# Routed results scattered to token order inside the routed loop, and read back by plain loads

## Chip, cores and metric

One NeuronCore of one Trainium2 chip runs the whole program in one launch. The metric is the device time of one execution in microseconds. TensorE is called PE, VectorE DVE, ScalarE ACT, GpSimd POOL and SyncE SP, as in the profile.

## The reference

A token block of 2048 rows of 256 goes through four residual steps. The change touches the second, a mixture of experts:

```python
x = x + L0_xattn(layernorm(x), ctx)     # attention
x = x + L0_ffn(layernorm(x))            # mixture of experts: this change
x = x + L1_xattn(layernorm(x), ctx)     # cross attention both ways
x = x + L1_ffn(layernorm(x))            # mixture of experts

def L0_ffn(x):                          # 8 routed experts, 2 shared experts
    out = sum(ffn(x, shared[i]) for i in range(2))
    rw, sel = top_k(x @ router.T + bias, 2); rw = softmax(rw)
    # each token adds rw[0]*ffn(x, expert[sel[0]]) + rw[1]*ffn(x, expert[sel[1]])
# ffn(x) = (silu(x @ w1.T) * (x @ w3.T)) @ w2.T, hidden width 512
```

With the inputs of the reference the eight experts are chosen 1002, 313, 991, 954, 396, 98, 6 and 336 times (4096 in all).

## The kernel before

Products are made in three PE passes of high and low parts (`mm3`, lines 74 to 78). The mixture of experts is a chain of three blocks. Every block ends with a barrier of all engines; the instructions of the next block start behind it.

1. First block of `experts` (line 536): the first shared expert on PE, and beside it the routing. It gives each of the 4096 (token, choice) pairs a slot. Slots are grouped by expert in tiles of `RT` = 256 rows, `NR` = 23 tiles; a tile that an expert does not fill is padded. `pos` holds the slot of each pair, `lists` the token of each slot, 0 for padding. `lists` is made by matmuls of one-hot rows (`list_rows`) and one copy out of PSUM (`lists_known`, line 722).
2. Second block of `experts` (line 823), the routed loop: for each tile, PE computes `hidden` and `result`, SP loads the next expert's weights (three loads of 512 KB per tile), POOL gathers the token rows of tile j + 4 by two indirect DMAs of 128 rows (`gather`, line 465) from `token_rows`. DVE copies the result of a tile into one of two buffers `ys` (line 896), then POOL stores it, 256 rows in slot order, with one DMA to `routed_results` (line 846), issues the gathers, waits until the store has landed and counts up `ysf` (lines 850, 851). DVE's copy for tile j waits for `ysf` of tile j - 2. With the counts above 20 tiles hold rows; tiles 20, 21 and 22 are padding alone.
3. `closing_expert` (line 179): the second shared expert in four parts of 512 tokens (b = 0 to 3), each with four pieces (c = 0 to 3). PE's order for a piece is `hidden(b, c)` (12 matmuls of 512 columns) and a `result` of the piece two back (12 of 256 columns). ACT makes `silu` (line 255) as soon as a `hidden` is done, DVE `gated` and `lo`. POOL brings the routed results into token order by 32 indirect gathers of 128 rows (`gather`, line 225), eight for each part b, three parts at once and the fourth after `inverse(0)`. DVE adds them to `X` (`add_routed`, line 311, one half at c = 2 and one at c = 3), and adds the shared expert's result (`add_result`) a part later. SP loads six weights of the next phase, 256 KB each, at the start of the block; ACT and DVE split the first of them (`next_weight`) at the start of part 1.

Between two blocks POOL clears the semaphores that the block before gave back (`sems`, line 113).

Of the kernel before, what the change touches and what calls it, by code (L numbers as in the profile page):

```python
# [34 lines left out]
NR = (2 * S + E * (RT - 1)) // RT  # L35

# [44 lines left out]
def build(nc, A, out):  # L81
    top = ExitStack()
    with top:
# [95 lines left out]
        def closing_expert(raw, w_hi, w_lo, XT_hi, XT_lo, w12, pos, rows_out, first_back, second_back, raw_loaded, Wt_hi, Wt_lo):  # L179
# [6 lines left out]
            with ExitStack() as ctx:  # L186
# [28 lines left out]

                @blk.sync
                def _(sp):
                    for k, name in enumerate(("L1_xattn_Wq_cT", "L1_xattn_Wk_cT", "L1_xattn_Wv_cT", "L1_xattn_Wq_sT",
                                              "L1_xattn_Wk_sT", "L1_xattn_Wv_sT")):
                        sp.dma_start(raw[:, k * DC * D:(k + 1) * DC * D].rearrange("p (c n) -> p c n", c=DC),  # L220
                                     A[name].rearrange("(c p) n -> p c n", p=P)).then_inc(raw_loaded[k], 16)

                @blk.gpsimd
                def _(pool):
                    def gather(b):
                        for i in range(b * TB, (b + 1) * TB):
# [70 lines left out]
                def _(dve):  # L297
# [13 lines left out]
                    def add_routed(b, h):  # L311

                        dve.wait_ge(gathered[b], 16 * 2 * TB)
# [107 lines left out]
        def experts(raw, loads, w_hi, w_lo, XT_hi, XT_lo, Fx, LG, w12, pos, table):  # L421
# [7 lines left out]
            NL = RB * (NR + 1)  # L429
            assert NR == 2 * NP + 1 and E * RT >= S  # L430
            rows_in = nc.dram_tensor("token_rows", (S, D), F32, kind="Internal").ap()
            rows_out = nc.dram_tensor("routed_results", (NR * RT, D), F32, kind="Internal").ap()
# [14 lines left out]
            with ExitStack() as outer:  # L447
                xr = sb(outer, "rxr", [P, 2, RB, D])
                x_hi, x_lo = split_pair(outer, "rx", [P, 2, DC, RT])
                lists = sb(outer, "lists", [P, NL], mybir.dt.uint32)  # L450
# [48 lines left out]
                with ExitStack() as ctx:  # L499
# [3 lines left out]
                    NI = NT * E + E * E + NR * E + P + NL + NT  # L503
# [4 lines left out]
                    def constant(n):  # L508
# [3 lines left out]
                        constant(n) for n in (NT * E, E * E, NR * E, P, NL, NT))  # L512
# [7 lines left out]
                    lane_u = sb(ctx, "lane_u", [P, 2 * NT], mybir.dt.uint32)  # L520
# [20 lines left out]
                    def one_hot(eng, k, i):  # L541
                        m = k * NT + i
                        eng.tensor_scalar(hot_r[k][:, i, :], lane, row[:, m:m + 1], None, ALU.is_equal).then_inc(hots[k], 1)
                        eng.tensor_scalar(hot_c[k][:, i, :], chunk, base[:, m:m + 1], ids[:, i:i + 1], ALU.is_equal,
                                          ALU.mult).then_inc(hots[k], 1)
# [12 lines left out]
                    def _(pool):  # L558
# [8 lines left out]
                        pool.iota(ids_i, pattern=[[P, NT]], base=0, channel_multiplier=1).then_inc(made, 1)  # L567
# [50 lines left out]
                    def _(dve):  # L618
# [70 lines left out]
                        def places():  # L689
                            first, end = tiles_b[:, 8:8 + E], tiles_b[:, 9:9 + E]  # L690
                            link(dve.tensor_tensor(scan_b[:, 8:, :], scan_a[:, 8:, :], within, ALU.add))
                            link(dve.scalar_tensor_tensor(out=slot[:, :, :], in0=first.unsqueeze(1).to_broadcast([P, NT, E]),
                                                          scalar=float(RT), in1=scan_b[:, 8:, :], op0=ALU.mult, op1=ALU.add))
                            for k, oh in enumerate((oh1, oh2)):
                                link(dve.tensor_tensor(t3[:, :, :], oh[:, :, :], slot[:, :, :], ALU.mult))
                                link(dve.reduce_sum(posf[:, k * NT:(k + 1) * NT], t3[:, :, :], AX))
                            link(dve.tensor_copy(pos[:, :, :].rearrange("p k i -> p (k i)"), posf[:, :]))
                            link(dve.tensor_scalar(lane_u[:, :], pos[:, :, :].rearrange("p k i -> p (k i)"), P - 1, None,
                                                   ALU.bitwise_and))
                            link(dve.tensor_copy(row[:, :], lane_u[:, :]))  # L700
                            dve.tensor_tensor(base[:, :], posf[:, :], row[:, :], ALU.subtract).then_inc(placed, 1)
# [114 lines left out]
                with ExitStack() as ctx:  # L816
# [23 lines left out]
                    def _(pool):  # L840
# [40 lines left out]
                    def _(dve):  # L881
# [11 lines left out]
                        def results(j, par):  # L893
                            dve.wait_ge(yd, j + 1)
                            dve.wait_ge(ysf, j + 1)
                            dve.tensor_copy(ys[:, par, :].rearrange("p (t d) -> p t d", d=D),
                                            wide[:, 0:512 * RB].rearrange("p (t n) -> p t n", n=512)[:, :, 0:D]).then_inc(ye, 1)

                        def tile(j, par, half, first):
# [4 lines left out]
                            if not first:  # L904
                                results(j - 1, 1 - par)
# [9 lines left out]
                        results(NR - 1, 0)  # L915
# [46 lines left out]
            return rows_out  # L962
# [1437 lines left out]
        with ExitStack() as ph:  # L2400
            w12 = sb(ph, "w12", [P, 2, NT])
            pos = sb(ph, "pos", [P, 2, NT], mybir.dt.uint32)
# [203 lines left out]
            rows_out = experts(shared_raw, loaded, w_hi, w_lo, XT_hi, XT_lo, Fx, LG, w12, pos, table)  # L2606
            rows_f = sb(ph, "rows_f", [P, NC * D])
            raw_loaded = sems(ph, "wq_c_loaded wk_c_loaded wv_c_loaded wq_s_loaded wk_s_loaded wv_s_loaded")
            closing_expert(shared_raw, w_hi[:, 1, :], w_lo[:, 1, :], XT_hi, XT_lo, w12, pos, rows_out, Fx, rows_f, raw_loaded,
# [35 lines left out]
```

## Time and profile before

| | |
|---|---|
| median of 3 runs | 1141.46 us (1141.2 to 1142.94) |
| the profiled execution | 1142.67 us |
| its span, first to last instruction | 1140.9 us |
| mean granted PE clock | 0.957 |
| PE, DVE, ACT, POOL busy | 91%, 62%, 45%, 34% of the span |
| routed loop, from PE's first matmul to its last | 320.6 to 530.1 us |
| closing expert, from PE's first matmul to the next phase's first | 539.6 to 634.1 us |

In a timeline a row has the start in us, the duration in us, the engine and line, the operation, what it writes and reads with shapes, how many instructions are merged, and in brackets the idle time of the engine before it and what ended it; "issue" means that nothing in the profile accounts for it, "remote" that no engine's record does, "PEq" a barrier. A row of the windows view has the stretch, its length, then the busy us and number of instructions of PE, PE weight loads, DVE, ACT and POOL, the granted PE clock (1.00 is 2.4 GHz, 0.50 is 1.2 GHz), the busy share of the DMA engines and GB/s. The view of one tile's instructions gives their duration in ns as least/median/most, and the DMA view the size of one transfer in KB and the median us from issue to landing. The page's groups give a group's busy us and mean ns of one, then idle time before them.

### The profile page before, as it was taken

How to read it: one execution, taken by the hardware profiler on the slowest of the kernel's cores; microseconds unless marked ns; L12 is line 12 of the kernel's file. 1: busy time of each engine (PE TensorE's matmuls, PEld its weight loads, DVE VectorE, ACT ScalarE, POOL GpSimd, SP SyncE). 2: the span in 40 equal slices, each digit the busy share in tenths (PEclk: the TensorE clock that was granted, in tenths of full speed). 3: DMA queues.
4: the chain of work that ended last, by engine and by line, in shares of the span. 5: the costliest groups of instructions: out<-in, count | busy, mean ns of one | idle time of the engine just before them, and what ended most of it. 6: DMA issues, size and time to landing. Idle time of an engine off the chain costs nothing. (4 is left out here: it accounts for less than half of the span.)

```text
span 1140.9 us, 19929 instructions
## 1 busy us (share of the span) xinstructions
PE 1034.3 (91%) x7208; PEld 955.9 (84%) x7208; DVE 710.9 (62%) x1690; ACT 517.8 (45%) x1086; POOL 386.4 (34%) x632
## 2 busy tenths in 40 slices
PE   2789999769989999996889999999999999999983
PEld 2678899658889999995678779999999899999983
DVE  4546777546668888884257655555445666776662
ACT  3435666433356667663134543333343544444441
POOL 2021554523432333220731110000003767767640
PEclk9899999969999999998779999999999999999995
DMA  6010000021067777883410330000000111011000
GB/s 210 20 56 1 1 1 1 1 74 56 5 200 231 231 240 239 231 230 108 140 42 10 94 102 1 20 1 1 1 1 10 20 29 28 20 29 29 19 11 10
DMA packets 56732, 78.56 MB, mean 69 GB/s; under 512 B 5393, under 2 KB 37265, under 8 KB 56657
## 3 DMA queue, kind: packets, MB, share of 16 engines
q1 hardware_dynamic: 37376, 50.03, 14.6%
q0 software_dynamic: 16304, 24.91, 7.9%
q10 hardware_dynamic: 2976, 2.63, 0.7%
q8 instruction: 45, 0.74, 0.3%
q14 instruction: 31, 0.25, 0.1%
HBM read 62.61 MB, written 14.94 MB: 68 GB/s over the span
## 5 line engine op out<-in xcount | busy, mean ns | idle before, releaser
L76 PE MATMUL bank<-V_hi,XT_lo 128*128 128x256 f32 x416 | 123.6, 297 | 1.2 <-DVE XT_lo L2153 1.2
L2153 DVE TENSOR_TENSOR XT_lo<-bank,XT_lo 128x512 fp32r<-128x512 f32 x116 | 73.3, 634 | 76.8 <-ACT XT_lo L1846 76.1
L1846 ACT ACTIVATE XT_lo<-bank 128x512 fp32r<-128x512 f32 x116 | 63.8, 552 | 118.7 <-PE bank L1605 118.0
L78 PE MATMUL bank<-V_hi,XT_lo 128*128 128x256 f32 x416 | 117.2, 282 | 0.0
L77 PE MATMUL bank<-V_lo,XT_lo 128*128 128x256 f32 x416 | 116.8, 281 | 0.0
L76 PE MATMUL bank<-rx_hi,expert_w_hi 128*128 128x256 f32 x368 | 106.0, 288 | 2.6 <-PEq L920 2.6
L78 PE MATMUL bank<-rx_hi,expert_w_lo 128*128 128x256 f32 x368 | 104.2, 283 | 0.0
L77 PE MATMUL bank<-rx_lo,expert_w_hi 128*128 128x256 f32 x368 | 104.1, 283 | 0.0
L2158 DVE TENSOR_REDUCE part<-wide 128x1 f32<-128x402 f32 (+1 forms) x116 | 72.5, 625 | 38.6 <-PE wide L78 36.6
L480 DVE TENSOR_TENSOR expert_w_lo<-sraw,expert_w_hi 128x1024 fp32r<-128x1024 f32 x72 | 88.0, 1222 | 11.9 <-ACT expert_w_hi L476 11.8
L76 PE MATMUL wide<-expert_w_hi,XT_hi 128*128 128x402 f32 (+1 forms) x232 | 91.4, 394 | 3.4 <-issue 2.4
L78 PE MATMUL wide<-expert_w_hi,XT_hi 128*128 128x402 f32 (+1 forms) x232 | 85.6, 369 | 0.0
L77 PE MATMUL wide<-expert_w_lo,XT_hi 128*128 128x402 f32 (+1 forms) x232 | 85.5, 369 | 0.0
L76 PE MATMUL bank<-XT_hi,expert_w_hi 128*128 128x512 f32 x160 | 67.0, 418 | 20.1 <-PEq L816 9.5
L76 PEld LDWEIGHTS bank<-V_hi,XT_lo 128*128 128x128 f32 x416 | 78.3, 188 | 4.6 <-DVE XT_lo L2153 2.9
L77 PEld LDWEIGHTS bank<-V_lo,XT_lo 128*128 128x128 f32 x416 | 78.9, 190 | 0.4
L78 PEld LDWEIGHTS bank<-V_hi,XT_lo 128*128 128x128 f32 x416 | 78.1, 188 | 0.0
L476 ACT ACTIVATE expert_w_hi<-sraw 128x1024 fp32r<-128x1024 f32 x72 | 75.6, 1050 | 2.1 <-DMA sraw<-w1T 1.5
L76 PEld LDWEIGHTS bank<-rx_hi,expert_w_hi 128*128 128x128 f32 x368 | 70.3, 191 | 2.7 <-issue 2.7
L78 PEld LDWEIGHTS bank<-rx_hi,expert_w_lo 128*128 128x128 f32 x368 | 70.4, 191 | 0.0
L77 PEld LDWEIGHTS bank<-rx_lo,expert_w_hi 128*128 128x128 f32 x368 | 70.2, 191 | 0.0
L77 PE MATMUL bank<-XT_lo,expert_w_hi 128*128 128x512 f32 x160 | 66.7, 417 | 0.4
(442 smaller groups left out, 3259.6 us busy)
## 6 DMA issues: line engine op xcount, KB each, us to landing
sraw<-w1T SPq DMA_DIRECT2D x25, 512.0 KB, 3.7
sraw<-w3T SPq DMA_DIRECT2D x25, 512.0 KB, 4.6
sraw<-w2T SPq DMA_DIRECT2D x25, 512.0 KB, 5.6
routed_results<-rys POOLq DMA_DIRECT2D x23, 256.0 KB
XT_hi<-queries POOLq DMA_DIRECT2D x16, 256.0 KB, 3.3
X<-x ACTq DMA_DIRECT2D x4, 512.0 KB, 12.1
token_rows<-Fx SPq DMA_DIRECT2D x4, 512.0 KB, 4.8
out<-X SPq DMA_DIRECT2D x16, 128.0 KB, 1.7
```

Source lines behind the costliest of these rows:

```text
L76: pe.matmul(out, wh, xh, start=first, stop=False)
L77: pe.matmul(out, wh, xl, start=False, stop=False)
L78: return pe.matmul(out, wl, xh, start=False, stop=last)
L476: act.activation(w_hi[:, par, piece(k)], raw[:, piece(k)], ACT.Copy).then_inc(whi, 1)
L480: dve.tensor_tensor(w_lo[:, par, piece(k)], raw[:, piece(k)], w_hi[:, par, piece(k)].bitcast(F32), ALU.subtract).then_inc(split_done[k], 1)
L1846: act.activation(weights(g, nk, 0), transposed(g, nk), ACT.Copy).then_inc(sem["high"], 1)
L2153: dve.tensor_tensor(weights(g, nk, 1), transposed(g, nk), weights(g, nk, 0).bitcast(F32), ALU.subtract).then_inc(sem["low"], 1)
L2158: dve.reduce_max(part[:, g:g + 1], in_wide(g, n), AX).then_inc(sem["chain"], 1)
```

## The change

The pairs get a new list. `back_lists` holds for each slot 1 + k * 2048 + token (k is the choice), and 0 for padding; `lists` is computed from it. In the routed loop POOL no longer stores a tile with one plain DMA: it scatters it with two indirect DMAs of 128 rows (`scatter_back`) to `results_by_token`, an array of 1 + 4096 rows in token order whose row 0 takes the padding. A scatter waits until the one before it has landed. The two gathers of tile j + 4 stand between the two scatters of tile j. The loop on POOL ends with tile 21; the result of tile 22 is copied by DVE into the weight staging buffer `raw`, and POOL scatters it in `closing_expert`, ahead of `inverse`.

In `closing_expert` the 32 indirect gathers are gone. SP waits for all 46 scatters, then issues nine plain loads of the rows (four parts of 1 MB, `load_back`), then the six weight loads. DVE's `add_routed` moves: its first half from c = 2 to c = 3 and its second half to c = 0 of the next part; part 3 keeps its places.

```diff
+NL = RT // P * (NR + 1)
@@ closing_expert
+                def load_back(sp, b):
+                    def load(dst, k, i, n):
+                        r = 1 + k * S + i * P
+                        sp.dma_start(dst.rearrange("p (i d) -> p i d", d=D),
+                                     rows_back[r:r + n * P, :].rearrange("(i p) d -> p i d", p=P)).then_inc(gathered[b], 16)
+                    i, n = b * TB, TB
+                    load(first_back[:, i * D:(i + n) * D], 0, i, n)
+                    n = min(n, NC - i)
+                    load(second_back[:, i * D:(i + n) * D], 1, i, n)
+                    if n < TB:
+                        load(rest[:, 0:(TB - n) * D], 1, i + n, TB - n)
                 @blk.sync
                 def _(sp):
+                    sp.wait_ge(stored_results, 16 * RT // P * NR)
+                    for b in range(NB):
+                        load_back(sp, b)
                     for k, name in enumerate(("L1_xattn_Wq_cT", ...
...
-                    def gather(b):
-                        for i in range(b * TB, (b + 1) * TB):
-                            for k in range(2):
-                                pool.indirect_dma_start(back(k, i), None, rows_out[:, :],
-                                                        bass.IndirectOffsetOnAxis(ap=pos[:, k, i:i + 1], axis=0))\
-                                    .then_inc(gathered[b], 16)
...
+                    for t in range(RT // P):
+                        scatter_back(pool, NR - 1, t, raw[:, 0:RT // P * D], rows_back, back_lists)
                     for b in range(NB - 1):
-                        gather(b)
-                    inverse(0)
-                    gather(NB - 1)
-                    for b in range(1, NB - 1):
                         inverse(b)
...
+                            if b and c == 0:
+                                add_routed(b - 1, 1)
...
-                            if c >= 2:
+                            if b == NB - 1 and c >= 2:
                                 add_routed(b, c - 2)
+                            elif b < NB - 1 and c == 3:
+                                add_routed(b, 0)
...
+        def scatter_back(pool, j, t, src, rows_back, back_lists):
+            n = RT // P * j + t
+            if n:
+                pool.wait_ge(stored_results, 16 * n)
+            pool.indirect_dma_start(rows_back[:, :], bass.IndirectOffsetOnAxis(ap=back_lists[:, n:n + 1], axis=0),
+                                    src[:, t * D:(t + 1) * D], None).then_inc(stored_results, 16)
@@ experts
+                            link(dve.tensor_scalar(list_u[:, :], spare[:, 0:NL], float(S - 1), None, ALU.add))
-                            dve.tensor_copy(lists[:, :], spare[:, 0:NL]).then_inc(listed, 1)
+                            dve.tensor_copy(back_lists[:, :], spare[:, 0:NL])
+                            dve.tensor_scalar(lists[:, :], list_u[:, :], S - 1, None, ALU.bitwise_and).then_inc(listed, 1)
...
-                        for j in range(NR):
+                        for j in range(NR - 1):
+                            if j:
+                                pool.wait_ge(stored_results, 16 * RB * j)
+                                pool.sem_inc(ysf, 1)
                             pool.wait_ge(ye, j + 1 + 1)
-                            pool.dma_start(rows_out[j * RT:(j + 1) * RT, :].rearrange("(t p) d -> p t d", p=P),
-                                           ys[:, j % 2, :].rearrange("p (t d) -> p t d", d=D)).then_inc(stored_results, 16)
+                            scatter_back(pool, j, 0, ys[:, j % 2, :], rows_back, back_lists)
                             if j + 4 <= NR:
                                 gather(pool, j + 4)
-                            pool.wait_ge(stored_results, 16 * (j + 1))
-                            pool.sem_inc(ysf, 1)
+                            scatter_back(pool, j, 1, ys[:, j % 2, :], rows_back, back_lists)
+                        pool.wait_ge(stored_results, 16 * RB * (NR - 1))
+                        pool.sem_inc(ysf, 1)
...
-                        results(NR - 1, 0)
+                        results(NR - 1, raw[:, 0:RB * D])
```

## Rows read from the trace of the kernel before

**Rows 1.** The page: PE's share, and the group of weight splits on DVE.
```profile
PE 1034.3 (91%) x7208; PEld 955.9 (84%) x7208; DVE 710.9 (62%) x1690; ACT 517.8 (45%) x1086; POOL 386.4 (34%) x632
...
L480 DVE TENSOR_TENSOR expert_w_lo<-sraw,expert_w_hi 128x1024 fp32r<-128x1024 f32 x72 | 88.0, 1222 | 11.9 <-ACT expert_w_hi L476 11.8
```
**Rows 2.** Windows: twenty tiles' worth of the routed loop, and a stretch of the closing expert.
```profile
345.00:505.00 160.00, 160.00 (x1366) 160.00 (x1365) 138.18 (x234) 109.64 (x216) 48.15 (x54) 1.00 0.80 235
...
560.00:570.00 10.00, 6.12 (x18) 3.54 (x18) 2.39 (x6) 0.00 (x0) 7.70 (x8) 0.59 0.36 104
```
**Rows 3.** Timeline of POOL in the routed loop: the stores of two tiles in succession.
```profile
505.46 0.75 POOL L846 DMA_DIRECT2D routed_results<-rys  x1 [5.63 <-DVE rys L896]
...
514.39 0.76 POOL L846 DMA_DIRECT2D routed_results<-rys  x1 [5.64 <-DVE rys L896]
```
**Rows 4.** Instructions on tile rxr: the gathers of the routed loop.
```profile
L470 POOL DMA_INDIRECT rxr<-token_rows,lists x48: 942/964/1450, 311.1 to 507.8; - x48
```
**Rows 5.** Timeline of all engines from the routed loop's end into the closing expert.
```profile
530.13 0.69 DVE L896 COPY rys<-wide 128x512 f32<-128x512 f32 x1 [1.06 <-PE wide L78]
531.12 0.71 POOL L846 DMA_DIRECT2D routed_results<-rys  x1 [7.09 <-DVE rys L896]
539.51 0.38 SPq L220 DMA_DIRECT2D sraw<-L_xattn_Wq_cT  x1
539.57 0.77 PE L76 MATMUL bank<-XT_hi,expert_w_hi 128*128 128x512 f32 x1 [9.48 <-PEq L816]
...
541.74 1.02 POOL L228 DMA_INDIRECT Fx<-routed_results,pos  x1 [9.90 <-issue]
```
**Rows 6.** Windows: the last store's data, the silence behind it, and loads at the start.
```profile
532.50:533.00 0.50, 0.00 (x0) 0.00 (x0) 0.00 (x0) 0.00 (x0) 0.00 (x0) 0.50 1.04 360
533.50:534.00 0.50, 0.00 (x0) 0.00 (x0) 0.00 (x0) 0.00 (x0) 0.00 (x0) 0.50 0.00 0
...
541.50:542.00 0.50, 0.50 (x3) 0.40 (x2) 0.00 (x0) 0.00 (x0) 0.26 (x1) 0.50 1.03 354
```
**Rows 7.** Timeline: DVE's last of the closing expert, PE's first behind it.
```profile
632.36 1.42 DVE L327 TENSOR_TENSOR X<-X,wide 128x256 f32<-128x256 f32 x4
...
634.09 0.48 PE L76 MATMUL bank<-XT_hi,expert_w_hi 128*128 128x512 f32 x1 [1.77 <-PEq L186]
```
**Rows 8.** Timeline of ACT: silu of pieces (0,2), (0,3), (1,0), (1,2) and (1,3).
```profile
550.61 0.60 ACT L255 ACTIVATE s1sil<-bank 128x512 f32<-128x512 f32 x1 [1.69 <-PE bank L78]
...
558.80 0.60 ACT L255 ACTIVATE s1sil<-bank 128x512 f32<-128x512 f32 x1 [7.08 <-remote]
...
575.71 0.60 ACT L255 ACTIVATE s1sil<-bank 128x512 f32<-128x512 f32 x1 [15.79 <-remote]
...
584.31 0.60 ACT L255 ACTIVATE s1sil<-bank 128x512 f32<-128x512 f32 x1 [5.96 <-PE bank L78]
...
588.54 0.60 ACT L255 ACTIVATE s1sil<-bank 128x512 f32<-128x512 f32 x1 [3.11 <-PE bank L78]
```
**Rows 9.** Timeline of PE in the closing expert: two of its idle stretches.
```profile
571.41 0.59 PE L76 MATMUL bank<-XT_hi,expert_w_hi 128*128 128x512 f32 x1 [1.57 <-issue]
...
603.78 0.38 PE L76 MATMUL wide<-expert_w_hi,s1g_hi 128*128 128x256 f32 x1 [1.71 <-DVE X L327]
```
**Rows 10.** Timelines of POOL and DVE: gathers of the closing expert, and DVE's wait.
```profile
550.84 0.94 POOL L228 DMA_INDIRECT rows_f<-routed_results,pos  x1 [0.30 <-issue]
...
571.49 0.94 POOL L228 DMA_INDIRECT rows_f<-routed_results,pos  x1 [0.30 <-issue]
...
554.34 0.88 DVE L319 SCALAR_TENSOR_TENSOR X<-Fx,w,X 128x256 f32<-128x256 f32 x2 [1.74 <-DMA rows_f<-routed_results,pos]
```
**Rows 11.** The DMA view: a plain store that POOL issues in the next phase.
```profile
queries<-expert_w_lo POOLq DMA_DIRECT2D x2, 512.0 KB, 5.0
```
**Rows 12.** Windows in the routed loop while a gather of padding alone moves.
```profile
511.00:512.00 1.00, 1.00 (x11) 1.00 (x10) 1.00 (x3) 0.46 (x1) 0.00 (x0) 1.00 1.07 75
```
**Rows 13.** Timeline of DVE: the lists leave PSUM.
```profile
310.01 0.20 DVE L724 CAST lists<-wide 128x48 uint32<-128x48 f32 x1
```

More of the change, by code:

```diff
@@ L177, in request_shared, with closing_expert @@
             return loaded
-        def closing_expert(raw, w_hi, w_lo, XT_hi, XT_lo, w12, pos, rows_out, first_back, second_back, raw_loaded, Wt_hi, Wt_lo):
+        def closing_expert(raw, w_hi, w_lo, XT_hi, XT_lo, w12, back_lists, rows_back, first_back, second_back, raw_loaded, Wt_hi, Wt_lo):
             tag = "s1"
@@ L311, in add_routed @@
                     def add_routed(b, h):
-                        dve.wait_ge(gathered[b], 16 * 2 * TB)
+                        dve.wait_ge(gathered[b], 16 * (2 if (b + 1) * TB <= NC else 3))
                         for k in range(2):
@@ L419, in _, with experts @@
                     result(NB - 1, FC - 1)
-        def experts(raw, loads, w_hi, w_lo, XT_hi, XT_lo, Fx, LG, w12, pos, table):
+        def scatter_back(pool, j, t, src, rows_back, back_lists):
[4 more added lines that the diff above has]
+                                    src[:, t * D:(t + 1) * D], None).then_inc(stored_results, 16)
+        def experts(raw, loads, w_hi, w_lo, XT_hi, XT_lo, Fx, LG, w12, lists, back_lists, table):
             NB, FC, TB = S // 512, F // P, 4
@@ L502, in experts @@
                     g_hi, g_lo = split_pair(ctx, "s0g", [P, FC, 512])
-                    NI = NT * E + E * E + NR * E + P + NL + NT
+                    NI = NT * E + E * E + NR * E + P + NL + 2 * NT
                     ints = sb(ctx, "ints", [P, NI], I32)
@@ L511, in experts @@
                     (rank_i, rank), (lim_i, lim), (tl_i, tl), (lane_i, lane), (chunk_i, chunk), (ids_i, ids) = (
-                        constant(n) for n in (NT * E, E * E, NR * E, P, NL, NT))
+                        constant(n) for n in (NT * E, E * E, NR * E, P, NL, 2 * NT))
                     rank, lim, tl = (t.rearrange("p (i e) -> p i e", e=E) for t in (rank, lim, tl))
@@ L519, in experts @@
                     posf, row, base = (sb(ctx, n, [P, 2 * NT]) for n in ("posf", "row", "base"))
-                    lane_u = sb(ctx, "lane_u", [P, 2 * NT], mybir.dt.uint32)
+                    pos_u, lane_u = (sb(ctx, n, [P, 2 * NT], mybir.dt.uint32) for n in ("pos_u", "lane_u"))
+                    list_u = sb(ctx, "list_u", [P, NL], mybir.dt.uint32)
                     count_e = sb(ctx, "count_e", [P, E])
@@ L543, in one_hot @@
                         eng.tensor_scalar(hot_r[k][:, i, :], lane, row[:, m:m + 1], None, ALU.is_equal).then_inc(hots[k], 1)
-                        eng.tensor_scalar(hot_c[k][:, i, :], chunk, base[:, m:m + 1], ids[:, i:i + 1], ALU.is_equal,
+                        eng.tensor_scalar(hot_c[k][:, i, :], chunk, base[:, m:m + 1], ids[:, m:m + 1], ALU.is_equal,
                                           ALU.mult).then_inc(hots[k], 1)
@@ L566, in _ @@
                         pool.iota(chunk_i, pattern=[[P, NL]], base=0, channel_multiplier=0).then_inc(made, 1)
-                        pool.iota(ids_i, pattern=[[P, NT]], base=0, channel_multiplier=1).then_inc(made, 1)
+                        pool.iota(ids_i.rearrange("p (k i) -> p k i", k=2), pattern=[[S, 2], [P, NT]], base=1,
+                                  channel_multiplier=1).then_inc(made, 1)
                         pool.wait_ge(made, 6)
@@ L696, in places @@
                                 link(dve.reduce_sum(posf[:, k * NT:(k + 1) * NT], t3[:, :, :], AX))
-                            link(dve.tensor_copy(pos[:, :, :].rearrange("p k i -> p (k i)"), posf[:, :]))
-                            link(dve.tensor_scalar(lane_u[:, :], pos[:, :, :].rearrange("p k i -> p (k i)"), P - 1, None,
-                                                   ALU.bitwise_and))
+                            link(dve.tensor_copy(pos_u[:, :], posf[:, :]))
+                            link(dve.tensor_scalar(lane_u[:, :], pos_u[:, :], P - 1, None, ALU.bitwise_and))
                             link(dve.tensor_copy(row[:, :], lane_u[:, :]))
@@ L891, in lo, with results @@
                                               ALU.subtract).then_inc(glo, 1)
-                        def results(j, par):
+                        def results(j, dst):
                             dve.wait_ge(yd, j + 1)
                             dve.wait_ge(ysf, j + 1)
-                            dve.tensor_copy(ys[:, par, :].rearrange("p (t d) -> p t d", d=D),
+                            dve.tensor_copy(dst.rearrange("p (t d) -> p t d", d=D),
                                             wide[:, 0:512 * RB].rearrange("p (t n) -> p t n", n=512)[:, :, 0:D]).then_inc(ye, 1)
@@ L904, in tile @@
                             if not first:
-                                results(j - 1, 1 - par)
+                                results(j - 1, ys[:, 1 - par, :])
                             split_low(dve, j + 1, 1 - par, 1)
@@ L961, in _ @@
                         result(NR - 1, 0, FC - 1)
-            return rows_out
+            return rows_back
         def ingest(tag, XT_hi, XT_lo, keep=None, statistics=True):
@@ L2401, in build @@
             w12 = sb(ph, "w12", [P, 2, NT])
-            pos = sb(ph, "pos", [P, 2, NT], mybir.dt.uint32)
+            lists, back_lists = (sb(ph, n, [P, NL], mybir.dt.uint32) for n in ("lists", "back_lists"))
             table = sb(ph, "table", [P, NR + 1], I32)
@@ L2605, in build @@
             assert 3 * DC * D <= 2 * W - DC * S
-            rows_out = experts(shared_raw, loaded, w_hi, w_lo, XT_hi, XT_lo, Fx, LG, w12, pos, table)
+            rows_back = experts(shared_raw, loaded, w_hi, w_lo, XT_hi, XT_lo, Fx, LG, w12, lists, back_lists, table)
             rows_f = sb(ph, "rows_f", [P, NC * D])
             raw_loaded = sems(ph, "wq_c_loaded wk_c_loaded wv_c_loaded wq_s_loaded wk_s_loaded wv_s_loaded")
-            closing_expert(shared_raw, w_hi[:, 1, :], w_lo[:, 1, :], XT_hi, XT_lo, w12, pos, rows_out, Fx, rows_f, raw_loaded,
+            closing_expert(shared_raw, w_hi[:, 1, :], w_lo[:, 1, :], XT_hi, XT_lo, w12, back_lists, rows_back, Fx, rows_f, raw_loaded,
                            Wt_hi, Wt_lo)
```

4 lines of the change are left out of this document (1 added, 3 removed).

## The prediction

> **What bounds the kernel now.** I read the page first, then the windows view cut by stage, then the timelines of single engines at the two places where the windows show PE below full work. PE is busy 91% of the span [rows 1], so the question is where it is not busy, or busy at half clock. In the routed loop there is nothing to win: from 345 to 505 us PE is busy all 160 us at clock 1.00 while POOL works 48 us [rows 2], and a tile comes every 8.93 us (505.46 to 514.39) [rows 3]. The 5.6 us that POOL waits for DVE in each tile [rows 3] is the room that the loop has for more POOL work.
>
> Two places lose time, and both lie where the change works. First, the block boundary. PE's last product is copied by DVE at 530.13 to 530.82, POOL issues the last store at 531.12, and then SP and PE start the next block only at 539.51 and 539.57; PE idles 9.48 us [rows 5]. The store's data has moved by 533.5, for 360 GB/s stand in the window up to 533.0 and none from 533.5 on [rows 6]. The other 6.0 us to 539.5 are shown as no engine's work; POOL's next row says 9.90 us of "issue" [rows 5]. At the following boundary, where POOL issued its last DMA some 35 us earlier, PE starts 0.31 us after DVE's last (632.36 + 1.42 = 633.78 to 634.09) [rows 7]. So the 6.0 us are a tail on POOL behind its DMAs, and not a price of the barrier.
>
> Second, the first half of the closing expert. An undisturbed piece takes 4.23 us from one silu to the next (584.31 to 588.54) [rows 8]. But silu (0,3) comes 8.19 us after (0,2), and (1,0) 16.91 us after (0,3); both waits end "remote", by no engine's record [rows 8]. In the same stretch PE is busy 6.12 of 10 us, at a granted clock of 0.59, with gaps that nothing explains (one of 1.57 us) [rows 2, 9]. All through it POOL issues indirect gathers, the last of the first batch at 571.49 [rows 10], and four us later the disturbance is over.
>
> **What goes: the 32 gathers of the closing expert.** From silu (0,2) at 550.61 five pieces to (1,3) would take 5 x 4.23 = 21.2 us and end at 571.8; it is 588.54 [rows 8]. That is 16.8 us. The second batch of eight gathers costs another 1.7 us, PE's idle time at 603.78 [rows 9]. How the gathers do it the trace does not say: DVE's wait for them is only 1.74 us [rows 10]. I take the whole 18.5 us as theirs because it starts and ends with them. The bounds are 1.7 us (DVE's own wait) and 18.5 us.
>
> **What moves: the last store.** The block now ends when DVE has copied tile 22 (530.8) and POOL is through with tile 21. POOL starts tile 21 where it does now, about 523.3 (one tile of 8.9 us after 514.39 [rows 3]). It scatters twice, each behind the landing of the one before. One trip is bounded below by the last store, 531.12 to 533.5, that is 2.4 us with nothing beside it [rows 5, 6], and from the nearest indirect transfer it is 3.5 us: the gather issued at 550.84 releases DVE at 554.34 [rows 10]. Two trips end at 528.1 to 530.3. Tile 21 is padding alone, so all its rows go to one row of memory. The nearest row for that is a gather of padding, which moved at 75 GB/s with the DMA engines at 1.07 [rows 12]; 128 KB at 75 GB/s are 1.7 us where 354 GB/s [rows 6] would take 0.4, so up to 1.3 us more for each, and 532.9 at the latest. With the same tail of 6.0 us the barrier opens at 534.1 to 538.9 instead of 539.5. I take 536.5, a gain of 3.0 us. The ends are 0 (the tail grows with the number of POOL's DMAs, 88 instead of 67) and 8.4 (no tail, as in [rows 7]: 531.1). PE starts on half clock either way, as now at 541.5 [rows 6].
>
> **What is added to the loop: two scatters for a store.** POOL's chain for a tile is scatter, two gathers under its trip, scatter, landing. An issue takes 0.96 us [rows 4]. The gathers end at 0.96 x 3 + 0.3 x 2 = 3.5 us, the same as one trip, so the second scatter goes at about 3.8 and lands at 7.3 us. The period is 8.93, so 1.6 us are left, and I cost the loop at nothing. What hides it is PE's 8.93 us a tile; `ysf` and the two `ys` buffers let single tiles run over. Behind POOL's waits stand the gathers for tile j + 4, which have three tiles of time. The DMA bytes stay as they are. If the cover is gone, each microsecond over costs some 20 us (next part). Padded tiles add up to 2 x 1.3 us, but those that are padding alone are the last three.
>
> **What is added elsewhere.** The routing has two more DVE operations of 128x48 ahead of the first gather; one takes 0.20 us [rows 13]. With the turn of a semaphore I take 0.3 us, from 0 (hidden by PE's work) to 0.6. In the closing expert, let PE start at T. POOL first clears semaphores, as now to T + 2.2 (541.74) [rows 5]. Two trips of 2.4 to 3.5 end at T + 7.0 to 9.2. SP then issues nine loads; the first 1 MB at 354 GB/s [rows 6] takes 3.0 us plus 2.4 of a trip, so it is there at T + 12.4 to 14.6. DVE wants it behind `gated(0,3)`, at T + 11.0 (550.61 - 539.57) + 4.2 + 1.3 = T + 16.5: no wait. The six weight loads stand behind 4 MB: 4.25 MB take 12.6 us, so `next_weight(0)` can run at T + 22 to 24. ACT reaches it at T + 11.0 + 2 x 4.2 + 1.2 = T + 20.6, so `silu(1,1)`, due at T + 23.7, starts up to 1 us late. PE has `result(0,3)` and `hidden(1,2)` in hand for about that long. I take 0.5 us, from 0 to 5 (trips of 5.0 us, [rows 11]). DVE's moved `add_routed` takes 1.7 us at c = 0, where it has that free within the piece's 4.23 us: nothing.
>
> **Sum.** -16.8 - 1.7 - 3.0 + 0.3 + 0.5 = -20.7 us against the span of 1140.9: 1120.2. The profiled execution took 1142.67, 1.8 us more than its span, and lies 1.2 above the median of 1141.46; from the median the sum gives 1120.8, say **1121 us**.
>
> **A rule against it.** DMAs that POOL issues showed no stall by DVE in the loop: 48 gathers took 942 to 1450 ns, median 964 [rows 4], beside a DVE that is busy 138 of 160 us [rows 2]. The Trainium skill, SBUF — State Buffer, section "SBUF: two separate sides", says that POOL cannot write its descriptors while a two-port operation of DVE holds the port that they share. As a mechanism here: each scatter's issue would wait for one weight split of 1.22 us [rows 1], the chain of 7.3 grows by 2.4 to 9.7 us, 0.8 us over the period, and twenty tiles make 16 us, that is 1137. By the rule that is the outcome; the rows above speak against it, so it gets 0.05.
>
> **The rivals.** (a) *The scatter chain becomes the loop's bound.* From 4.4 us a trip on, two trips and their waits fill the 8.93 us. For it: a POOL store in another phase needs 5.0 us [rows 11], though of four times the bytes, and the loop's DMA engines are 0.80 busy [rows 2]. At 5.0 us the chain is 10.2, 1.3 us over, and twenty tiles cost 26 us: 1147, slower than before. Chance 0.13, partly at smaller overruns (1130 to 1147). (b) *The stall of the closing expert is not the gathers'.* It may come with the entry into unrolled code, as PE's unexplained gaps allow; against it, the later half of the block has none of it once the gathers are through. If all 16.8 us stay: 1138; if half, 1129. Chance 0.15. (c) *The loads come late*, with trips of 5.0 us in the closing block: `next_weight(0)` holds ACT for 5 us: 1126. Chance 0.07.
>
> **How the numbers follow.** The forecast (1115 to 1126) has 0.60. The range takes in (b), (c), the rule and the milder part of (a): 1115 to 1138, which leaves out under 2 in 10. A difference of 0.2% (2.3 us) is about what a measurement of this kernel can tell from no change. Faster by more than that: 0.60 + 0.12 of (b) + 0.07 + 0.05 of (a) + 0.01 of the rule = 0.85. Within it: 0.06. Slower: 0.09, mostly (a).
>
> **What would show it.** In the routed loop of the changed kernel PE stays busy with a tile every 8.93 us, and POOL still waits for DVE ahead of each first scatter; if (a) holds, POOL's rows show no such wait and DVE's copy waits. The boundary's idle time of PE shrinks from 9.48 to about 6 us. In the closing expert silu (0,3) and (1,0) follow at 4.2 us with no "remote" wait, PE has no "issue" gaps, and PE's first matmul of the next phase comes 76 us after T, not 94.5. If those gaps stay with POOL silent, (b) is right. A late load would stand as ACT's wait for the first of the six weights.

## The result, and the profile after

The changed kernel takes 1156.6 us (median of ten, 1151.1 to 1164.0) where the kernel before takes 1143.55: a ratio of 1.0112, 95% interval 1.0082 to 1.0143. It is slower by 1.1%; the forecast was 1121 us. The execution that was profiled took 1147.4 us, less than any of the ten, so its rows show the lower end of the loss; here and below a ratio leaves out executions more than 1.5% above the quickest of their kernel, and a median does not. Its span is 1145.6 us, 4.7 more than before. Where the other executions lose some 9 us more, no trace of this kernel shows.

The page: the shares, and the group of the new scatters (busy, mean ns | idle before, releaser).

```profile
PE 1036.5 (90%) x7208; PEld 960.4 (84%) x7208; DVE 710.6 (62%) x1692; ACT 517.5 (45%) x1086; POOL 399.6 (35%) x623
...
L438 POOL DMA_INDIRECT results_by_token<-rys,back_lists x44 | 51.5, 1170 | 112.6 <-DMA results_by_token<-rys,back_lists 79.8
```

POOL waits 79.8 us for its own scatters to land. Before, it waited for DVE ahead of each store [rows 3]. Timeline of POOL in the loop (start, duration, idle time before it): the first scatter, one tile in the middle, and the end.

```profile
336.53 1.73 POOL L438 DMA_INDIRECT results_by_token<-rys,back_lists  x1 [8.88 <-DVE rys L920]
...
399.44 1.01 POOL L438 DMA_INDIRECT results_by_token<-rys,back_lists  x1 [3.30 <-DMA results_by_token<-rys,back_lists]
400.75 1.42 POOL L488 DMA_INDIRECT rxr<-token_rows,lists  x1 [0.30 <-issue]
402.47 0.96 POOL L488 DMA_INDIRECT rxr<-token_rows,lists  x1 [0.30 <-issue]
404.65 1.00 POOL L438 DMA_INDIRECT results_by_token<-rys,back_lists  x1 [1.22 <-DMA results_by_token<-rys,back_lists]
...
500.00 1.00 POOL L438 DMA_INDIRECT results_by_token<-rys,back_lists  x1 [4.02 <-DMA results_by_token<-rys,back_lists]
...
505.74 1.58 POOL L438 DMA_INDIRECT results_by_token<-rys,back_lists  x1 [1.92 <-DMA results_by_token<-rys,back_lists]
512.86 1.96 POOL L438 DMA_INDIRECT results_by_token<-rys,back_lists  x1 [5.55 <-DVE rys L920]
...
525.29 1.96 POOL L438 DMA_INDIRECT results_by_token<-rys,back_lists  x1 [5.31 <-DVE rys L920]
...
546.36 0.97 POOL L438 DMA_INDIRECT results_by_token<-rys,back_lists  x1 [3.03 <-DVE sraw L920]
549.80 0.97 POOL L438 DMA_INDIRECT results_by_token<-rys,back_lists  x1 [2.47 <-DMA results_by_token<-rys,back_lists]
```

From the first scatter, 336.53, to the first of tile 21, 546.36, POOL takes 9.99 us a tile on average, two trips of 5.0 each. The pace isn't even: 10.5 us for the first six tiles (336.53 to 399.44), 9.14 for the next eleven (to 500.00), 11.6 for the last four. DVE's copies of the results, in DVE's timeline (a split of weights among them):

```profile
335.56 0.69 DVE L920 COPY rys<-wide 128x512 f32<-128x512 f32 x1
...
390.43 0.69 DVE L920 COPY rys<-wide 128x512 f32<-128x512 f32 x1
...
499.88 0.68 DVE L920 COPY rys<-wide 128x512 f32<-128x512 f32 x1
...
512.13 0.69 DVE L920 COPY rys<-wide 128x512 f32<-128x512 f32 x1 [3.22 <-POOLq L868]
...
524.56 0.69 DVE L920 COPY rys<-wide 128x512 f32<-128x512 f32 x1 [2.16 <-POOLq L868]
525.17 1.22 DVE L498 TENSOR_TENSOR expert_w_lo<-sraw,expert_w_hi 128x1024 fp32r<-128x1024 f32 x1
...
536.38 0.69 DVE L920 COPY rys<-wide 128x512 f32<-128x512 f32 x1 [3.04 <-POOLq L868]
...
545.65 0.69 DVE L920 COPY sraw<-wide 128x512 f32<-128x512 f32 x1 [2.83 <-POOLq L868]
```

The first 18 periods average (499.88 - 335.56) / 18 = 9.13 us, against 8.93 [rows 3]. POOL's lag, from a copy to the first scatter of its tile, grows from 1.0 us (336.53 - 335.56) to 9.0 (399.44 - 390.43) in six tiles, which uses up the two `ys` buffers; up to tile 17 it then stays near 9, as POOL just keeps pace. The last four periods take 12.25, 12.43, 11.82 and 9.27 us: each copy waits for POOL's queue. The gathers that POOL issues in its tiles 16 to 19 fetch padding alone; in tile 20 it issues none.

The boundary and the closing expert, in the timelines of PE and ACT:

```profile
560.56 0.77 PE L77 MATMUL bank<-XT_hi,expert_w_hi 128*128 128x512 f32 x1 [16.71 <-PEq L837]
...
636.96 0.47 PE L77 MATMUL bank<-XT_hi,expert_w_hi 128*128 128x512 f32 x1 [1.77 <-PEq L187]
```
```profile
571.39 0.60 ACT L263 ACTIVATE s1sil<-bank 128x512 f32<-128x512 f32 x1 [1.69 <-PE bank L79]
...
575.62 0.60 ACT L263 ACTIVATE s1sil<-bank 128x512 f32<-128x512 f32 x1 [3.11 <-PE bank L79]
...
579.85 0.60 ACT L263 ACTIVATE s1sil<-bank 128x512 f32<-128x512 f32 x1 [3.12 <-PE bank L79]
...
584.87 0.63 ACT L280 ACTIVATE expert_w_hi<-sraw 128x512 fp32r<-128x512 f32 x1 [3.90 <-DMA sraw<-L_xattn_Wq_cT]
...
593.34 0.60 ACT L263 ACTIVATE s1sil<-bank 128x512 f32<-128x512 f32 x1 [3.90 <-PE bank L79]
```

Silu (0,2), (0,3) and (1,0) come 4.23 us apart with no "remote" wait [rows 8]. From PE's start to the next phase it is 636.96 - 560.56 = 76.4 us, where it was 634.09 - 539.57 = 94.5 [rows 5, 7]. The profiled sum against the kernel before: first copy +0.5 (335.56 for 335.04), 18 periods +3.8 (164.3 for 18 x 8.92), the last four +11.2 (45.8 for 34.6), copy to PE's start +5.5 (560.56 - 546.34 for 539.57 - 530.82), closing expert -18.1, all after it +1.8. That is +4.7.

### The profile page after: what moved, and what is told of

It reads as the page before. It is cut to its first block and busy times, and to the rows that moved or that the text cites. A ratio compares the mean times of both kernels' runs of the same rounds, so it can differ in the third digit from the quotient of the medians.

```text
span 1145.6 us, 19951 instructions
## 1 busy us (share of the span) xinstructions
PE 1036.5 (90%) x7208; PEld 960.4 (84%) x7208; DVE 710.6 (62%) x1692; ACT 517.5 (45%) x1086; POOL 399.6 (35%) x623
## 5 line engine op out<-in xcount | busy, mean ns | idle before, releaser
L438 POOL DMA_INDIRECT results_by_token<-rys,back_lists x44 | 51.5, 1170 | 112.6 <-DMA results_by_token<-rys,back_lists 79.8
L881 ACT ACTIVATE rsil<-bank 128x256 f32<-128x256 f32 x92 | 35.2, 383 | 82.7 <-PE bank L79 73.1
```

Of the source, the lines that this page charges most:

```text
L438: pool.indirect_dma_start(rows_back[:, :], bass.IndirectOffsetOnAxis(ap=back_lists[:, n:n + 1], axis=0), src[:, t * D:(t + 1) * D], None). ...
L881: act.activation(sil[:, c % 2, :], banks[c % 2][:, 0:RT], ACT.Silu).then_inc(sd, 1)
```

## The experiments

Theory 1 is that two round trips in series are the loop's chain. Its rivals are the single row that all padding is written to (2), the scatter as such (3), the gathers ahead of a scatter (4), their repeated row (5) and the weight loads beside it (8). Theories 6 and 7 concern PE's products and the boundary.

**spread_rows.** Distinct rows for padding in the scatters, in short (the array and the loads from it grow with them):

```
+pad = (spare == 0) * (chunk + ids[:, 0:1])
-back_lists = spare
+back_lists = spare + 48 * 128 - pad
```

> The changed kernel, but each padding slot of a scatter has a row of memory of its own (48 x 128 spare rows) in place of row 0. Two more DVE operations of 128x48 in the routing, under 0.5 us. Theory 1 (the chain of two round trips one behind the other is the bound, whatever the rows): the loop's first scatters stay some 10 us apart, the time stays at 1152 to 1160. Theory 2 (writes to one row stand in line): the trips fall below 4.4 us, tiles come every 8.9 us, PE's last product of the loop comes near 531 instead of 543.9, and the time falls to 1125 to 1135.

Its executions run from 1134.4 to 1169.4 us, with a median of 1152.9; the ratio is 1.0003 (0.9953 to 1.0052). POOL's timeline: the last scatter of the loop, and the second of the closing block.

```profile
558.28 0.97 POOL L438 DMA_INDIRECT results_by_token<-rys,back_lists  x1 [1.70 <-DMA results_by_token<-rys,back_lists]
...
573.14 0.97 POOL L438 DMA_INDIRECT results_by_token<-sraw,back_lists  x1 [1.70 <-DMA results_by_token<-sraw,back_lists]
```

The wait for a landing with nothing beside it is 1.70 us, 2.47 with one row (549.80 above): 0.8 us for a scatter that is all padding. But four of the last copies still stand 11.4 to 12.5 us apart and the loop's chain stays, at 10.4 us a tile in this execution. Theory 2 falls as the cause.

**no_wait_between.** The same, and the second scatter of a tile doesn't wait for the first:

```
-if n:
+if n and t == 0:
     pool.wait_ge(stored_results, 16 * n)
```

> The rows of spread_rows, and POOL no longer waits for the first scatter of a tile ahead of the second; it still waits for both ahead of the next tile. Theory 1: the chain is scatter, two gathers, scatter and one trip, 3.8 + 5.0 = 8.8 us, just under 8.93, so the loop comes back to 8.9 to 9.2 us a tile and the time to 1125 to 1135. Theory 2, or if the transfers themselves are short of bandwidth: as spread_rows.

1141.85 us, ratio 0.998 (0.9941 to 1.0019), by the ratio not told apart from spread_rows. Less than theory 1 promised: POOL still waits 75.5 us for landings, as the chain didn't become 8.8 us but 9.84 a tile. The second scatter, issued right behind two gathers, is the long one (5.5 us on average to the next scatter, for 4.2 of the first), as at 441.51 to 447.55:

```profile
441.51 1.00 POOL L438 DMA_INDIRECT results_by_token<-rys,back_lists  x1 [0.31 <-issue]
447.55 1.00 POOL L438 DMA_INDIRECT results_by_token<-rys,back_lists  x1 [5.04 <-issue]
```

**together.** As no_wait_between, with the two gathers behind both scatters:

```
 scatter_back(pool, j, 0, ...)
+scatter_back(pool, j, 1, ...)
 gather(pool, j + 4)
-scatter_back(pool, j, 1, ...)
```

> As no_wait_between, with the gathers behind both scatters of a tile. Theory 1: scatter, scatter and a trip are 1.3 + 5.0 = 6.3 us, POOL waits for DVE again ahead of each first scatter, tile period 8.93; PE's idle time at the boundary is 1 us of DVE's copy and the tail of some 7.2 us, 8.3 us in place of 16.7; time 1143.6 - 18.1 (closing expert) - 1.2 (boundary, 8.3 for 9.5) + 0.9 (lists) = 1125. If the loop's loss came from the bytes or from POOL's issues, it stays over 1140.

1127.8 us, ratio 0.9878 (0.9847 to 0.991), and its four executions lie within 1.7 us. The waits of POOL and of PE (total us, times, longest):

```profile
POOL results_by_token L438 <- DVE rys L925: 72.7, 22, 7.1
```
```profile
PE bank L77 <- PEq L842: 5.2, 1, 5.2
```

POOL waits for DVE again, and no landing holds it. The copies stand 9.12 us apart on average and 8.7 to 9.7 at the end. So POOL's chain was the cause of most of the loop's loss. Against no_wait_between only the order is new, and it is worth 14 us. Part of that is plain arithmetic: the second scatter goes 2.0 us after the first, where it went 4.2 after it.

**plain_halves.** The changed kernel's order and waits, with plain stores in place of scatters (the order by token is left out):

```
-pool.indirect_dma_start(rows_back[:, :], IndirectOffsetOnAxis(back_lists[:, n:n + 1], 0), src[...])
+pool.dma_start(rows_back[n * P:(n + 1) * P, :], src[...])
```

> The changed kernel with each scatter replaced by a plain store of the same 128 rows, in slot order, with the same waits; the closing expert reads the first 4096 slots, so the return to token order is left out. Theory 1: the trip of a POOL DMA under the loop's load is what counts and hardly differs: the loop stays over 9.3 us a tile and the time over 1140. Theory 3 (the scatter as an indirect write is slow): trips fall to 3 us or less, 8.93 us a tile, POOL waits for DVE again, and the time is 1125 to 1130.

1126.9 us, ratio 0.9865 (0.9829 to 0.9902). POOL's waits:

```profile
POOL results_by_token L438 <- DVE rys L919: 98.7, 21, 8.9
POOL results_by_token L438 <- DMA results_by_token<-rys: 23.4, 18, 4.6
```

Here theory 1 missed: two plain trips in series fit into the period, as the prediction had reckoned. A plain store's issue takes 0.58 us and its second goes 4.0 us after the first with both gathers between. It is the indirect write in this loop that doesn't fit.

**gathers_last.** The changed kernel with the order of together; all waits and row 0 stay:

```
 scatter_back(pool, j, 0, ...)
+scatter_back(pool, j, 1, ...)
 gather(pool, j + 4)
-scatter_back(pool, j, 1, ...)
```

> The changed kernel with one edit: POOL issues the two gathers for tile j + 4 behind the second scatter and not between the two. All waits are kept, and padding goes to row 0 as in the changed kernel. In the changed kernel's trace DVE's copies of the results stand 9.07 us apart over most of the loop and 12.2, 12.4, 11.8 and 9.3 us apart over the last four, where each pair of gathers fetches padding. Theory 4 (a scatter lands behind the gathers that POOL issued ahead of it on the same queue): the second trip falls from 5.0 to some 3.5 to 4 us, the last four periods fall to under 10 us, and the time to 1130 to 1142. If the scatter's trip is its own, nothing changes: 1150 to 1160.

1140.6 us, ratio 0.9971 (0.994 to 1.0002), 16 us less than the changed kernel by the medians, for a swapped line. The execution that was profiled took 1147.7 us, as long as the changed kernel's, so its trace shows only a part of this. The last copies come 9.5, 10.6, 10.1 and 8.4 us apart, as theory 4 says for the padding gathers. But over the whole loop POOL's cadence is (544.51 - 336.50) / 21 = 9.9 us a tile, hardly less than 9.99, and PE now waits for gathered rows, once for 5.2 us:

```profile
PE bank L514 <- DMA rxr<-token_rows,lists: 8.6, 4, 5.2
```

So the trace bears theory 4 out for the end of the loop and not for the rest of it. In the page all POOL transfers are on one queue, q0. The Trainium skill, DMA: Bandwidth & Descriptors, section "SWDGE vs HWDGE vs iDMA", states that only one software queue is allocated; the trace agrees.

**both_spread.** spread_rows, with distinct rows for the gathers' padding too:

```
-lists = (spare + S - 1) & (S - 1)
+lists = (spare + 48 * 128 + S - 1 - pad) & (S - 1)
```

> The rows of spread_rows, and the gathers' padding too takes 128 different rows in place of one row 128 times; the order and the waits are the changed kernel's. Theory 5 (the slow gathers of one repeated row hold the scatters behind them): the periods of 11.4 to 12.5 us at the end of the loop fall to 9.1 to 10, PE's last product of the loop comes 8 to 10 us earlier than in spread_rows, time 1140 to 1145. If the repeated row costs nothing, it stays as spread_rows, 1153, with runs from 1134 to 1169.

1135.4 us, ratio 0.9915 (0.9889 to 0.9941). DVE's copies at the end, and in POOL's timeline a second scatter and the first of the next tile:

```profile
510.05 0.69 DVE L926 COPY rys<-wide 128x512 f32<-128x512 f32 x1
...
519.12 0.69 DVE L926 COPY rys<-wide 128x512 f32<-128x512 f32 x1
```
```profile
514.49 1.00 POOL L438 DMA_INDIRECT results_by_token<-rys,back_lists  x1 [0.50 <-issue]
518.46 1.00 POOL L438 DMA_INDIRECT results_by_token<-rys,back_lists  x1 [2.98 <-DMA results_by_token<-rys,back_lists]
```

The last copies but one are 9.07 us apart, for 11.4 to 12.5 in spread_rows. A scatter behind a pair of padding gathers, from its issue to the next scatter's, takes 4.0 us here (514.49 to 518.46) and took 7.1, 6.6 and 6.1 in the changed kernel (505.74 to 512.86 the first). So theory 5 holds: reading one row 128 times [rows 12] costs the gather little that anyone waits for, and the scatter behind it much. Order and waits are the changed kernel's here, and POOL still takes (542.66 - 344.10) / 21 = 9.46 us a tile, 4.73 a trip.

**half_loads.** The changed kernel with half the bytes in SP's weight loads (the other half of each weight stays that of an earlier tile):

```
+c = (DC if k < 2 else FC) // (1 if first else 2)
-sp.dma_start(raw[:, piece(k)]..., A[w][ds(e, 1), :, :]...)
+sp.dma_start(raw[:, piece(k)]...[:, 0:c, :], A[w][ds(e, 1), 0:c * P, :]...)
```

> The changed kernel with SP's weight loads of tiles 1 to 22 cut to half their bytes (the first half of the rows of each matrix), so the experts' products use stale second halves; nothing else is changed, and padding is as in the changed kernel. Theory 8 (the weight loads, which keep the DMA engines 0.8 busy, make a scatter's trip 5.0 us in place of the 3.4 us that it takes in the empty closing block): the DMA share falls to about 0.45, trips in the first part of the loop to 3.5 to 4.2 us, POOL waits for DVE there ahead of each first scatter; the last four tiles with their padding gathers may stay slow; time 1135 to 1145. If the trip is set by the scatter itself or by the gathers beside it, trips stay at 5 us and the time at 1150 to 1160.

1131.9 us, ratio 0.9895 (0.9868 to 0.9923). The window of [rows 2], and POOL's waits:

```profile
345.00:505.00 160.00, 154.93 (x1285) 153.49 (x1285) 129.41 (x219) 102.04 (x203) 82.44 (x67) 1.00 0.49 138
```
```profile
POOL results_by_token L438 <- DMA results_by_token<-rys,back_lists: 44.3, 13, 4.6
POOL results_by_token L438 <- DVE rys L921: 43.3, 10, 8.8
```

The time falls by 25 us, but the trip hardly does: POOL's cadence is (533.5 - 334.1) / 21 = 9.5 us, or 4.75 a trip for 5.0. The load is a part of it, and the last tiles profit most (copies 8.0 to 10.3 us apart). Theory 8's size was wrong.

**before_retired.** The kernel before, with a drain on POOL after every fourth tile:

```
 pool.sem_inc(ysf, 1)
+if j % 4 == 3:
+    pool.drain()
```

> The kernel before with one edit: after every fourth tile of the routed loop POOL runs a drain, which waits for its own DMAs and retires them, in the time in which it waits for DVE. Theory 7 (the tail at the boundary is POOL retiring the DMAs that it issued in the block, about 0.08 us for each: 6.0 us for 67): only the DMAs since the last of these drains are left, the tail falls to under 1 us, PE's idle time at the boundary from 9.48 to 4 to 5 us, and the time by 5 us, ratio 0.9955. If the tail is a fixed price of the block's end, the boundary stays at 9.5 us and the time is the same.

1141.8 us, ratio 0.9967 (0.9942 to 0.9992). PE's timeline at the boundary, and in the closing expert:

```profile
532.33 0.77 PE L76 MATMUL bank<-XT_hi,expert_w_hi 128*128 128x512 f32 x1 [4.23 <-PEq L816]
...
569.90 0.58 PE L76 MATMUL wide<-expert_w_hi,s1g_hi 128*128 128x256 f32 x1 [12.70 <-DVE s1g_lo L308]
```

The boundary gives 5.25 us (9.48 to 4.23), and the copies stay 8.92 us apart: theory 7 holds. In this execution the closing expert, with its gathers, took 5 us more (631.49 - 532.33 = 99.2, was 94.5), and by the medians (1141.8 for 1144.3) only half of the gain reached the end. Why its stall grew is open.

**shifted.** The kernel of together, with an unused tile where the list stood before:

```
 x_hi, x_lo = split_pair(outer, "rx", [P, 2, DC, RT])
+sb(outer, "gap", [P, 48])
```

> As together, with one unused tile of 128x48 where the list stood in the kernel before, which moves the tiles behind it (rsil, rgate, rg, rys) by 192 bytes. In the kernel before a tile takes 8.92 us and in the others 9.07 or more; the 24 products of the second layer have a mean of 276 to 277 ns there and 283 to 285 in the changed kernel, the other 48 are alike. Theory 6 (where rg lies against the weights sets the pace of these products): 276 ns and 8.92 us a tile come back, 22 x 0.15 to 0.2 = 3.3 to 4.4 us less than together, 1123.5 to 1124.5. If the difference comes from POOL's extra work, the period stays at 9.07 to 9.12 and the time at 1127.8.

1127.7 us, ratio 0.9845 (0.9801 to 0.989): the time of together. The second layer's products, in the changed kernel and in shifted (mean ns behind the comma):

```profile
L78 PE MATMUL wide<-expert_w_lo,rg_hi 128*128 128x256 f32 x140 | 39.6, 283 | 0.0
L79 PE MATMUL wide<-expert_w_hi,rg_lo 128*128 128x256 f32 x140 | 39.6, 283 | 0.0
```
```profile
L79 PE MATMUL wide<-expert_w_hi,rg_lo 128*128 128x256 f32 x140 | 38.9, 278 | 0.0
L78 PE MATMUL wide<-expert_w_lo,rg_hi 128*128 128x256 f32 x140 | 38.7, 276 | 0.0
```

The products are quicker, yet tiles come 9.7 and 8.6 us apart by turns; what holds every other tile isn't settled (together has the same turns, 9.7 and 8.7).

**before_shifted.** The kernel before, with that tile ahead of `rx`; one execution:

```
+sb(outer, "gap", [P, 48])
 x_hi, x_lo = split_pair(outer, "rx", [P, 2, DC, RT])
```

> The kernel before with one unused tile of 128x48 ahead of rx, so that rx and all behind it lie 192 bytes further on; the weights and rxr stay. Theory 6 (the place of a product's two operands against each other sets its pace): the weights and rx lay at the same place modulo 256 bytes and now do not, so the 48 products of the first layer fall from a mean of 283 to 288 ns to 276 ns, and the tile from 8.92 to some 8.6 us if PE alone sets it. The second layer's 24 stay at 276 or go back to 283. If place does not matter, all means stay and the tile takes 8.92 us.

The one execution took 1148.3 us, where those of the kernel before ran from 1140.6 to 1147.6; its loop starts 4.5 us later than in the trace of before (339.55 for 335.04), so this one time decides nothing. The first layer's products, before and here:

```profile
L78 PE MATMUL bank<-rx_hi,expert_w_lo 128*128 128x256 f32 x287 | 81.2, 283 | 0.0
L77 PE MATMUL bank<-rx_lo,expert_w_hi 128*128 128x256 f32 x287 | 81.2, 283 | 0.0
```
```profile
L78 PE MATMUL bank<-rx_hi,expert_w_lo 128*128 128x256 f32 x290 | 80.6, 278 | 0.0
L77 PE MATMUL bank<-rx_lo,expert_w_hi 128*128 128x256 f32 x290 | 80.3, 277 | 0.0
```

The tile takes 8.83 us in place of 8.92 (445.47 to 454.30), and two of the second layer's three products went to 284 and 285 ns. Nothing but places was changed, so place sets the pace, as theory 6 has it, with less gain than it gave.

**best** and **best_shifted.** The edits of both_spread, no_wait_between and together, the unused tile behind `rx` or ahead of it, and drains:

```
 pool.sem_inc(ysf, 1)
+if j % 4 == 0 and j:
+    pool.drain()
 pool.wait_ge(ye, j + 1 + 1)
```

> All that the runs point to, in the changed kernel: distinct rows for padding in scatters and gathers, both scatters of a tile without a wait between and ahead of the gathers, the 192 bytes of shifted, and a drain of POOL after every fourth tile as in before_retired. Against together: PE's idle time at the boundary falls from 5.2 to about 1.3 us, so the time from 1127.8 to 1122 to 1125. If the drains wait for gathers in flight and hold the next scatter, tiles go over 9.2 us and the time stays at 1127 or above.

> As best, with the unused tile ahead of rx in place of behind it, so rx and rg both lie 64 bytes off the weights' place modulo 256 bytes. Theory 6: all 72 products of a tile at 276 ns; if PE sets the tile, 48 x 6.5 ns = 0.3 us a tile and 7 us in all come off, 1116 to 1118. If something else holds the loop (in shifted the tiles came 9.70 and 8.60 us apart by turns though the products were quicker), the time is that of best.

1119.3 us, ratio 0.9796 (0.977 to 0.9822), and 1116.9, ratio 0.9777 (0.9746 to 0.9808): both are faster than either kernel, and not told apart from each other. PE's first product of the closing expert in best:

```profile
535.57 0.47 PE L77 MATMUL bank<-XT_hi,expert_w_hi 128*128 128x512 f32 x1 [1.05 <-PEq L844]
```

The boundary's idle time is 1.05 us. That is 4.1 less than in together, as expected; another 2.3 us stand in the closing expert, which starts at a higher clock (below), and 2.4 in the loop (copies 9.01 us apart for 9.12).

## Why the prediction was wrong

- *The gathers of the closing expert, -16.8 and -1.7; the wait at* `next_weight(0)`*, +0.5.* Right. The prediction's sum for this stretch is -18.0, measured -18.1; ACT's wait at 584.87 stands where it was put, and PE has no "issue" gaps. Rival (b) is out: with the gathers gone the stall is gone. How they did it was not tried.
- *"I cost the loop at nothing."* This step failed. From the forecast of 1120.2 for the span to the 1145.6 of the profiled execution it is 25.4 us: 15.0 are the loop's, 8.5 the boundary's (below), 1.9 all else. In the loop one term failed: the trip of a scatter, put at 2.4 to 3.5 us from a plain store and a gather in the nearly empty chip. In the loop it is 5.0, past the 4.4 us from which rival (a) decides. With nothing beside it, it is 2.7 (0.97 + 1.70), inside the bounds. What adds to it are the gathers on the same queue (gathers_last: 16 us of time), the padding that these fetch (both_spread against spread_rows: 17 us by the medians, 0.9% or 10 us by the ratios), the loads (half_loads) and longer issues. These overlap, and no run parts the 5.0 us among them: spread padding alone leaves 4.73 and half the loads 4.75. The one row that showed so long a trip, 5.0 us [rows 11], was read as a matter of its size.
- *How the overrun is paid.* Rival (a) multiplied 1.3 us by twenty tiles. In the trace the chain overran most in the first six tiles, inside the two `ys` buffers, then ran at 9.14 us, about PE's own pace, and the last four tiles, with their padding gathers, paid 11.2 us. The profiled 1147.4 hits the rival's 1147, by another sum, which is luck; the median of 1156.6 is above it. The chance of 0.13 was too small.
- *Padding, "up to 1.3 us more for each" scatter.* The size was right (0.8), the place was not: the gathers of padding delay the scatters behind them, which the prediction didn't consider.
- *The boundary, -3.0, of 0 to -8.4.* It is +5.5 from the last copy, +7.2 in PE's idle time (16.71 for 9.48). Tile 21's scatters weren't done when the loop ended; they started at 546.36, behind the last copy. And the tail grew, to some 7.3 us (from the last landing, about 553.2, to 560.56), as the end of 0 feared: before_retired shows that it goes with the DMAs that POOL has issued since its last drain. In together, where the loop holds, the boundary gains 4.3 us.
- *The list, +0.3.* The first copy comes 0.5 us later; no run tells that from the spread of earlier phases.
- *The rule on the shared port, 0.05.* The traces show such waits, and the prediction read too much into [rows 4]: in the kernel before, none of the 40 gathers from 330 us on began inside a weight split, and the one at 325.81 that did took 1.45 us. In the changed kernel 26 of the 82 indirect issues from 330 to 545 us begin inside a split, and they take 1.57 us on average, the others 0.99. The scatter at 525.29 took 1.96 us, to 0.86 behind the end of the split that ran from 525.17 to 526.39; all 26 end 0.83 to 0.89 us behind their split. The Trainium skill, SBUF — State Buffer, section "SBUF: two separate sides", says that an operation of DVE with two SBUF inputs holds the port that it shares with POOL for its whole length, against a POOL operation that reads SBUF; the trace agrees for the indirect DMAs. Plain stores show nothing of it: in plain_halves 23 that began inside a split took 0.57 us, 22 others 0.58. The size was wrong: the mean issue of a scatter is 1170 ns for 969, so four issues of a tile grow by 0.2 us each, 0.8 in all and not 2.4.
- *Not in the sum at all:* the tile's 8.92 us became 9.07 even where POOL kept up (plain_halves), and the list's new place moved `rg` and slowed 24 products by 6 to 7 ns each, 0.15 us. That this is the cause isn't shown: in shifted the products came back and the mean of the tiles did not (199.94 / 22 = 9.09).

## What to carry to other kernels

Price the round trip of an added DMA by a row under the same load and the same queue order, and count what stands ahead of it on its queue; a chain with waits between its links takes that price twice, and buffers hide an overrun only until they are full, here after six tiles. Give padding rows of its own, on the read side as well as the write side: then writes need no order among themselves, and the wait can go. Retire a block's POOL DMAs in time that POOL has to spare, not at the barrier.

## What the runs showed of the hardware that was not expected

- The time at the end of a block goes with the DMAs that POOL issued in it: PE's idle time is 9.48 us after 67 and 4.23 when drains had retired all but three; the drain of POOL itself is in no row of the profile.
- Products of 128x256 take 276 to 278 or 283 to 285 ns by where their two operands lie against each other: a move of 192 bytes changes it (before_shifted, shifted).
- An indirect DMA that POOL issues inside a weight split of DVE takes until some 0.85 us behind the split's end, 1.57 us on average for 0.99; a plain store isn't held (0.57 for 0.58).
- After an idle time of 1.05 us PE goes on at full clock: 0.47 us for its first product, and 1.00 granted from 536 to 546 us in best; after 5.2 us it starts with 0.77, and 0.69 is granted from 541 to 551 us in together. The closing expert takes 73.9 us in best (609.44 - 535.57) and 76.2 in together (617.39 - 541.22). Shifted, which differs from together only by places, takes 75.1 after 5.2 us of idle time, so not all of the 2.3 us need be the clock.
